# Row scatters of the expert routing issued at other places of the attention loop

### What is the reference?

```python
x = x + _L1_xattn_ref(_layernorm(x), ctx, ctx, gamma)       # 8 heads of 32 over 512 positions
x = x + _L1_ffn_ref(_layernorm(x), gate_w, gate_b, bias, w1, b1, w2, b2)

def _L1_ffn_ref(...):                                       # 8 experts, hidden 352
    scores = xf @ gate_w.T + gate_b + bias
    top_scores, top_idx = jax.lax.top_k(scores, 2)
    gates = softmax(top_scores)
    comb = sum(one_hot(top_idx, 8) * gates[..., None], axis=1)
    h = silu(einsum('td,ehd->teh', xf, w1) + b1)
    y = einsum('teh,edh->ted', h, w2) + b2
    return einsum('ted,te->td', y, comb)
```

### What was edited?

Only the table that places the scatters in the attention loop changes. A key is the unit, the position in its tuple is the part, and an entry is (batch, row group), each giving two scatters.

```diff
-            sent_in = {9: ((0, 0),), 10: ((0, 1), None, (0, 2)), 11: ((0, 3),), 13: ((1, 4), None, (1, 5)), 14: ((1, 6), None, (1, 7)),
-                       15: ((2, 8), (2, 9))}
+            sent_in = {8: (None, (0, 0)), 9: ((0, 1),), 10: ((0, 2),), 11: ((0, 3),), 12: (None, (1, 4), (1, 5)), 13: ((1, 6), (1, 7)),
+                       14: (None, (2, 8), (2, 9))}
```

### What does the profiler show before the change?

The page is one execution under the profiler, slowest core; times in us unless marked ns, Lnnn a source line. Parts: engine busy times, 40 slices in busy tenths (PEclk is TensorE's granted clock), DMA queues, the critical chain, the costliest instruction groups (busy, mean ns, idle before and its releaser), DMA issues.

```text
span 767.3 us, 14396 instructions
## 1 busy us (share of the span) xinstructions
PE 722.9 (94%) x4285; PEld 304.1 (40%) x4285; DVE 571.2 (74%) x1108; ACT 405.7 (53%) x757; POOL 355.9 (46%) x349
## 2 busy tenths in 40 slices
PE   4999999899999999899999999999998798999995
PEld 2444444444444444312222222222224454555553
DVE  5688888798685959688888898899967566555553
ACT  2544444563655647157877777777785333222221
POOL 4665444213102031255666557785665643444333
PEclk9999999999999999989999999999999999999999
DMA  8999890006547297233434334453565767998975
GB/s 309 383 111 239 269 339 0 1 1 223 183 150 256 65 353 270 88 98 102 106 84 118 102 100 125 115 168 83 159 222 118 178 140 104 150 158 136 137 111 69
DMA packets 114182, 117.51 MB, mean 153 GB/s; under 512 B 54840, under 2 KB 78264, under 8 KB 113856
## 3 DMA queue, kind: packets, MB, share of 16 engines
q1 hardware_dynamic: 103008, 94.48, 41.8%
q0 software_dynamic: 10384, 22.02, 16.9%
q10 hardware_dynamic: 720, 0.13, 0.1%
HBM read 43.61 MB, written 59.56 MB: 134 GB/s over the span
## 4 chain that ended last, share of the span: by engine, by line
PE 30%; DMA 12%; issue 7%; DVE 4%; POOL 1%; ACT 1%; POOLq 1%; another core or an unknown queue 1%; DVEq 0%; ACTq 0%
PE l_b L1511 9%; PE l_sm L1530 8%; PE l_pv L1522 7%; DMA out<-t_room,t_tag 6%; DMA out<-l_pvs,t_tag 4%; PE l_a L1452 3%; PE l_b L1465 2%; DVE l_negm L1744 2%; DMA out<-l_sums,t_tag 1%; PE l_b L1502 1%; DMA out<-l_r,t_tag 1%; POOLq L1203 1%; PE l_b L1459 1%; POOL out L1213 0%
## 5 line engine op out<-in xcount | busy, mean ns | idle before, releaser
L1652 ACT ACTIVATE t_room<-l_b 128x512 f32<-128x512 f32 x256 | 139.2, 596 | 35.9 <-PE l_b L1511 33.7
L1744 DVE TENSOR_REDUCE l_negm<-l_a 128x2 f32<-128x1024 f32 x64 | 75.2, 1220 | 10.3 <-PE l_a L1452 10.0
L1130 PE MATMUL l_a<-w1h,h_stack 128*128 x312 | 76.2, 313 | 2.6 <-DVE l_stack L1183 1.8
L1159 ACT ACTIVATE l_stack<-l_stack 128x352 f32<-128x352 f32 x39 | 19.4, 497 | 104.6 <-DVE l_stack L1183 101.5
L1744 DVE TENSOR_REDUCE h_negm<-l_a 128x2 f32<-128x1024 f32 x56 | 65.9, 1220 | 9.4 <-PE l_a L1452 9.4
L1522 PE MATMUL l_pv<-t_room,l_vt 128*32 128x512 f32 x512 | 69.1, 612 | 0.1
L1530 PE MATMUL l_sm<-t_room,ones_f 128*32 128x512 f32 x512 | 68.2, 605 | 0.0
L825 PE MATMUL ps_st<-f_xt,wg 128*128 128x512 fp8e4 x256 | 66.2, 381 | 0.1
L825 PE MATMUL ps_r<-f_xt,wg 128*128 128x512 fp8e4 x256 | 65.7, 379 | 0.0
L974 POOL TENSOR_TENSOR X<-X,f_y 128x512 f32<-128x512 f32 x16 | 20.4, 1272 | 79.5 <-ACT f_y L875 79.5
L1213 POOL DMA_INDIRECT out<-t_room,t_tag x20 | 31.4, 1571 | 40.2 <-DMA out<-t_room,t_tag 17.3
(11 more groups left out here) (296 smaller groups left out, 1544.8 us busy)
## 6 DMA issues: line engine op xcount, KB each, us to landing
slots_x<-empty SPq DMA_DIRECT2D x8, 2376.0 KB, 11.2
slots_x<-empty SPq DMA_DIRECT2D x7, 2112.0 KB, 16.0
h_stack<-h_wide SPq DMA_DIRECT2D x96, 64.0 KB
l_stack<-h_wide SPq DMA_DIRECT2D x96, 64.0 KB
f_stage<-in_w SPq DMA_DIRECT2D x8, 704.0 KB, 7.2
f_stage<-in_w SPq DMA_DIRECT2D x8, 512.0 KB
h_wide<-in_ctx SPq DMA_DIRECT2D x16, 256.0 KB
l_vt<-in_ctx_t SPq DMA_DIRECT2D x16, 256.0 KB, 3.1
```

What stands on the lines that cost most here:

```text
L1130: mm = pe.matmul(self.HP[i % 2][:, 0:self.H], T.xt[i % T.AHEAD][:, xp * self.FC + f, :], self.w1[wp][:, bass.ds(e, 1), f * self.H:(f + 1) ...
L1652: act.activation(weights_at(u, c, h)[:, :], B[t % 2][:, :], ACT.Exp, scale=SCALE).then_inc(b_ok, 1)
L1744: dve.tensor_reduce(negm[u % 2][:, 2 * half:2 * half + 2, j], A[half][:, :, :], AX.X, ALU.max, negate=True)\
```

### How long did it take before?

| | before |
|---|---|
| time, median of 3 | 769.31 us |
| time of the profiled execution | 769.02 us, span 767.3 us |
| TensorE matmul busy | 722.9 us (94%) |
| VectorE busy | 571.2 us (74%) |
| ScalarE busy | 405.7 us (53%) |
| GpSimd busy | 355.9 us (46%) |
| scatters to `slots_x` (L2100) | 32 of them, 1005 ns each on average |
| first and last scatter start | 473.2 and 625.0 us |

### Did it help?

The edit cost 0.52% of the run time.

The changed kernel takes 773.12 us (median of 6 runs, 772.34 to 775.30) against 769.31 us (median of 6, 767.78 to 771.27). The ratio is 1.0052, with a 95% interval of 1.0034 to 1.0070: slower by about 4 us, outside the predicted range of 765.5 to 773.0 us.

What follows compares the result with a forecast made beforehand. The prediction took TensorE to bound the kernel through the attention units, with no work removed. It summed 769.3 + 0.7 + 0.3, less nothing, to 770.3 us and predicted 770.2 us, range 765.5 to 773.0 us.

Steps and rivals of the forecast that it cites:

- the earlier scatters bring nothing: At the start of the expert tiles: first matmuls waited 0.84 us on issue, on no transfer, so the gain is off the path.
- the expected 4 us of an earlier first tile load: After the attention units: the first tile load, at 576.92 and held by the scatters, should move forward by about 4 us.
- a pair ahead of the reciprocals delays VectorE in units 8, 12 and 13: Attention units 8, 12, 13: VectorE's maxima held back a few tenths each, partly absorbed by TensorE; 0.3 us added.
- in unit 14 the pair passes on about 0.7 us to the chain after the handover: GpSimd's queue, unit 14: of 2.35 us some 1.7 us is absorbed; the addition to X slips, passing on about 0.7 us.
- the 5.3 us wait for an unknown queue: After the handover, amid dense transfers: if earlier tile loads thin traffic and the 5.30 us wait goes, about 764.5 us.

### Why was the prediction wrong?

The forecast was 770.2 us, 0.9 us over the kernel before; the kernel became 3.8 us slower. The direction was right, with a chance of 0.32 given to it.

The main cause of the measured outcome: a pair of scatters, 2.4 us of GpSimd's in-order queue, was put right ahead of the reciprocal products in units 8 and 12. VectorE's normalisation waited for them, its row maxima came 2.7 us later in unit 8 and 2.3 us later in unit 12, and TensorE waited for the maxima, 1.5 and 1.6 us. Unit 8 grew from 16.2 to 17.6 us and unit 12 from 16.2 to 18.1 us, in all profiles that have the pair in that place of these units and in none of the others. With the pair behind the products in both units, and unit 12's second pair moved to unit 13, the kernel took 772.64 us and not 775.26, on a chip where the kernel before took 771.47 us.

- **Said: the earlier scatters bring nothing, as the first expert matmuls wait for no transfer.** Right. Still, the expected 4 us of an earlier first tile load did not come about: it started at 576.48 us and not 576.92, since the table of tiles on which it waits was now ready at 575.5 us and not at 572.5.
- **Said: a pair ahead of the reciprocals delays VectorE in units 8, 12 and 13, "by a few tenths each, some of which TensorE absorbs; I add 0.3 us".** This is the step that failed. The mechanism was right and the term of 0.3 us was too small: unit 8 cost 1.4 us and unit 12 cost 1.9 us, and about 3.1 us was left at the handover. Unit 13 was named wrongly: it took 16.05 us before and 15.9, 16.8 and 16.1 us in the three profiles of the change. The prediction read no row of these units. In units 8 and 12 of the profile before, the row split follows GpSimd's products without a wait, and the normalisation begins 0.9 us behind the second product (466.13 to 467.06 us in unit 8), against a delay of 2.4 us. In units 13 and 14 the split waited 1.9 and 1.7 us for ScalarE, which takes up most of such a pair.
- **Not seen: that the kernel before already had pairs ahead of the products, at no cost.** They stood one place earlier, ahead of the row power, where GpSimd otherwise stands idle for 4 us. Unit 9 took 16.20 us with such a pair and unit 8 took 16.19 us without one. In units 8 and 12 the change put the pair behind this idle time.
- **What made the cost larger:** the late normalisation ran beside the whole of GpSimd's row split (a subtraction) and took 2.11 us; it took 1.25 us before and 0.68 us at 580.21 us, when GpSimd stood idle. The normalisation reads two operands from SBUF, and the split beside it reads SBUF too. The Trainium skill, "SBUF — State Buffer", section "Who interferes with whom", says that a VectorE instruction with two SBUF inputs contends with a GpSimd instruction that reads SBUF, and calls the ports that they share an exclusive lock. The trace agrees: in unit 8 the normalisation ended 0.55 us behind the split before (468.31 and 467.76) and 0.56 us behind it after (471.65 and 471.09), though it began 0.46 us behind the split's start before and 0.40 us ahead of it after. So the 0.9 us between the second product and the normalisation were no room: its end moved with the split, from 5.75 to 8.50 us behind the unit's logits. In unit 12 the second pair of scatters moved too, to a place ahead of the addition to X. That addition then ran beside another VectorE instruction, which took 1.61 us and not 0.54, and TensorE waited 0.51 us once more; that the one follows from the other is read from the times and was not tried alone.
- **Said: in unit 14 the pair passes on about 0.7 us to the chain after the handover.** About right: VectorE's row statistics, which wait for that addition, began 13.6 us ahead of the first expert matmul before and 12.9 us ahead of it after, and in the three profiles of the change the first add comes 15.6 to 16.1 us after the first expert matmul, and 15.3 us before. With the pairs of units 8 and 12 behind the products and the one of unit 14 left ahead of them, the kernel was 1.2 us slower than before: from the logits of unit 6 to the first expert matmul it took 151.2 us against 151.4, and from there to the first add 16.5 us.
- **Said: if the 5.3 us wait for an unknown queue went away, the time would be about 764.5 us.** One profile of the changed kernel was of this kind: no stall, 767.05 us. The second had it, at 8.3 us, and took 776.95 us. It went by chance and not by the change. Cutting the eight scatters beside it from 2112 to 64 bytes a row left the wait at 6.8 us, so their traffic is not its cause either. The prediction was also at odds with itself here: 770.3 less 5.3 is 765.0 us and not 764.5, and the range began at 765.5 us, so it left this case out.

What stays open is what makes this stall 5 or 8 us long, and how much of the loss it carries. TensorE's wait in it was 5.3 and 6.8 us in the two profiles with the order of before, 8.3 and 8.1 us in two of the three with the change, and none in the third; it was 7.3 us with the pairs of units 8 and 12 behind the products. With only groups 0 to 3 moved the kernel was 3.4 us slower while its attention part was only 1.8 us longer, and the wait was 8.25 us. From the first expert matmul to the end of the span the two profiles with the order of before took 185.5 and 187.8 us, and the two with the change and the stall 189.6 us each; the one without the stall took 181.0 us. So a part of the cost, some 2 us or more in a single execution, can sit there. No run separates it.

### What carries over to other kernels?

An instruction moved in an in-order queue delays what stands behind it, so look for the idle time of that queue, unit by unit, and put the instruction ahead of it: here a pair of 2.4 us was free ahead of an idle time of 4 us and cost 1.4 and 1.9 us behind it. Read the slack of the consumer in the very unit where the instruction lands, as a slack seen in one unit doesn't hold for its neighbours. Where the consumer runs beside an instruction of the delayed engine, see what its end follows: here the normalisation ended 0.55 us behind GpSimd's split, so what delayed the split delayed it in full. A profiled execution should be compared with the median before its lines are believed: here it was 6 us faster than the median of its kernel.

### What did the runs show of the hardware?

- VectorE's two-input normalisation of 128x512 took 0.68 us beside an idle GpSimd, 1.25 us in its usual place, and 2.11 us where it began just ahead of GpSimd's row split. In units 8 and 12, before and after, it ended 0.55 to 0.56 us behind the split.
- ScalarE and VectorE stop together shortly after the handover, in seven of eight profiles, by 5.3 to 8.6 us on ScalarE. In this stretch the instruction queue q14 moves two loads (0.02 MB). In the seven profiles the two loads lie 4 to 8 us apart; in the one without the stall both fall into the same microsecond (610 to 611). The stall did not shrink when the share of the scatter queue fell from 59.0% to 10.8%. That it is a wait for instructions is argued from the loads and not shown.
- The granted clock of TensorE in the stretch from 605 to 630 us was 0.93 with the 5.3 us wait, 0.86 with the 5.9 us wait, 0.80 with the waits of 6.8 to 8.3 us (five profiles), and 1.00 without one. In the profile before, TensorE stood idle from 606.96 us, and from 612 to 614 us it was granted 0.50, the lower of its two levels (1.2 GHz). So a longer idle time there came with more time at the lower level, on top of the wait itself.
